# Small transposes taken in row halves, between the scores of the two ranks, in an fp32 mixture-of-experts attention kernel

## The diff under test

The four small transposes are done as transposes of 64 rows by 128 columns, the two row halves into two banks (`ps_m` and `ps_v`, which become one tensor of two banks), and ScalarE's copy puts the halves side by side. They stand between the scores of rank 0 and those of rank 1. The waits for their source and for both banks stand in the middle of rank 0's scores. ScalarE copies them before rank 0's first exponential, not after it. VectorE evacuates V between the two maxima of rank 1. In cycle 4 the logits are issued ahead of the V projection, and VectorE adds their bias after the first maximum of rank 1; Q and K wait for that.

```diff
+            def transpose_rows(src, done, n=2):
+                for j in range(n):
+                    for o in HALVES:
+                        last = pe.transpose((ps_m, ps_v)[o // 64][:, j * 64:(j + 1) * 64], src[o:o + 64, j * 128:(j + 1) * 128],
+                                            ident[o:o + 64, o:o + 64])
+                last.then_inc(s[done], 1)
+            def small_rows_wait(b, p, q2, q1, n):
+                if q1 is not None and p == 0:
+                    pe.wait_ge(s["xn_ready"], 2 * q1 + 2)
+                elif q2 is not None and p == 2:
+                    pe.wait_ge(s["xn2_ready"], 2 * q2 + 2)
+                elif q2 is not None and p == 4:
+                    pe.wait_ge(s["hrb_ready"], 2 * q2 + 2)
+                elif q2 is not None and p == 5:
+                    pe.wait_ge(s["goh_ready"], q2 + 1)
+                else:
+                    return
+                ps_m_free(b, p, q2, q1)
+                ps_v_emptied(n)
...
-            def scores(n, p):
+            def scores(n, b, p, q2, q1):
...
                     for j in range(2):
+                        if r == 0 and j == 1:
+                            small_rows_wait(b, p, q2, q1, n)
...
                     last.then_inc(s["scores_ready"], 1)
+                    if r == 0:
+                        small_rows(p, q2, q1)
...
                 if exists(n + 1):
                     ps_m_free(b, p, q2, q1)
-                if q1 is not None and p == 0:
-                    normed_t(q1)
-                if q2 is not None and p == 2:
-                    routed_t(q2)
+                    small_rows_read(p, q2, q1)
                 if q2 is not None and p == 4:
-                    router_hidden_t(q2)
-                if q2 is not None and p == 5:
-                    choices_t(q2)
+                    logits(q2)
...
                     v_proj((p + 1) % PAIRS)
-                    small_m_free(p, q2, q1)
+                    if q2 is not None and p == 4:
+                        pe.wait_ge(s["lg_ready"], q2 + 1)
                     qk_proj((p + 1) % PAIRS)
...
-                if q2 is not None and p == 4:
-                    logits(q2)
                 if p == 4 and exists(n - PAIRS):
-                    if q2 is not None:
-                        pe.wait_ge(s["lg_ready"], q2 + 1)
                     project(b - 1)
# ScalarE
-                exp(n, p, 0, 0)
                 if q1 is not None and p == 0:
                     normed_t(q1)
...
-                for c in range(1, 4):
+                for c in range(4):
                     exp(n, p, 0, c)
# VectorE
                 maxes(n, p, 0)
-                maxes(n, p, 1)
+                maxes(n, p, 1, (0,))
+                if q2 is not None and p == 4:
+                    logits(q2)
+                if exists(n + 1):
+                    v_evac(n + 1, (p + 1) % PAIRS)
+                maxes(n, p, 1, (1,))
...
                 if exists(n + 1):
-                    v_evac(n + 1, (p + 1) % PAIRS)
                     q_evac(n + 1, (p + 1) % PAIRS, b if p + 1 < PAIRS else b + 1)
```

More of the change, by code:

```diff
@@ L140, in xlstm_moe_attention, with row_halves, from_halves @@
         ps_t = [ps_tt[:, i * 512:(i + 1) * 512] for i in range(2)]
-        ps_v = ps("ps_v", [128, 512])
-        ps_m = ps("ps_m", [128, 512])
+        ps_mv = ps("ps_mv", [128, 1024])
+        ps_m, ps_v = ps_mv[:, 0:512], ps_mv[:, 512:1024]
         small_m = ps_m[:, 0:T]
+        def row_halves(tab, n=2):
+            return tab[:, 0:n * 128].rearrange("p (j o q) -> p o j q", o=2, q=64)
+        def from_halves(n=2):
+            return ps_mv[:, :].rearrange("p (o c) -> p o c", o=2)[:, :, 0:n * 64].rearrange("p o (j q) -> p o j q", q=64)
         names = """x_in x_first x_next w_in w_first w_small kb_ready zero ident_ready consts b_ready tail_zero expand_ready
@@ L311, in _, with normed_t @@
             act.wait_ge(s["b_ready"], 3)
-            def normed_t(q, bank=small_m):
+            def normed_t(q, bank=None):
                 act.wait_ge(s["xn_ps"], q + 1)
-                act.activation(x_nT[:, :], bank[:, 0:T], ACT.Copy).then_inc(s["xnT_ready"], 1)
+                dst = row_halves(x_nT) if bank is None else x_nT[:, :]
+                src = from_halves() if bank is None else bank[:, 0:T]
+                act.activation(dst, src, ACT.Copy).then_inc(s["xnT_ready"], 1)
             def forget_input(q):
@@ L337, in hidden_tokens, with routed_t, router_hidden_t @@
                 act.activation(h_tok[:, :], bank[:, 0:T], ACT.Copy).then_inc(s["htok_ready"], 1)
-            def routed_t(q, bank=small_m):
+            def routed_t(q, bank=None):
                 act.wait_ge(s["xn2_ps"], q + 1)
-                act.activation(x_hT[:, :], bank[:, 0:T], ACT.Copy).then_inc(s["xhT_ready"], 1)
-            def router_hidden_t(q, bank=small_m):
+                dst = row_halves(x_hT) if bank is None else x_hT[:, :]
+                src = from_halves() if bank is None else bank[:, 0:T]
+                act.activation(dst, src, ACT.Copy).then_inc(s["xhT_ready"], 1)
+            def router_hidden_t(q, bank=None):
                 act.wait_ge(s["hrT_ps"], q + 1)
-                act.activation(hr_T[:, :], bank[:, 0:128], ACT.Relu).then_inc(s["hrT_ready"], 1)
+                dst = row_halves(hr_T, 1) if bank is None else hr_T[:, :]
+                src = from_halves(1) if bank is None else bank[:, 0:128]
+                act.activation(dst, src, ACT.Relu).then_inc(s["hrT_ready"], 1)
             def gate_exp(q):
@@ L349, in gate_exp, with choices_t, dst @@
                 act.activation(ediff[:, :], diff[:, :], ACT.Exp).then_inc(s["ediff_ready"], 1)
-            def choices_t(q, bank=small_m):
+            def choices_t(q, bank=None):
+                def dst(tab):
+                    return row_halves(tab) if bank is None else tab[:, :]
+                src = from_halves() if bank is None else bank[:, 0:T]
                 act.wait_ge(s["goh_ps"], q + 1)
-                act.activation(ohT[:, :], bank[:, 0:T], ACT.Copy).then_inc(s["ohT_ready"], 1)
+                act.activation(dst(ohT), src, ACT.Copy).then_inc(s["ohT_ready"], 1)
                 if not (isinstance(q, int) and q == 0):
                     act.wait_ge(s["gcur_ready"], q)
-                act.activation(g_T[:, :], bank[:, 0:T], ACT.Copy).then_inc(s["gT_ready"], 1)
+                act.activation(dst(g_T), src, ACT.Copy).then_inc(s["gT_ready"], 1)
             def exp(n, p, r, c):
@@ L637, in v_evac, with maxes @@
                                   over_tiles(v_b[:, p * 128:(p + 1) * 128]), ALU.add).then_inc(s["v_ready"], 1)
-            def maxes(n, p, r):
+            def maxes(n, p, r, heads=(0, 1)):
                 u = 2 * (p % 4) + r
-                dve.wait_ge(s["scores_ready"], 2 * n + r + 1)
-                for h in range(2):
+                if heads[0] == 0:
+                    dve.wait_ge(s["scores_ready"], 2 * n + r + 1)
+                for h in heads:
                     dve.tensor_reduce(negmax[:, u * 4 + 2 * h:u * 4 + 2 * h + 2],
@@ L819, in transpose2, with small_rows @@
                 last.then_inc(s[done], 1)
+            def transpose_rows(src, done, n=2):
[17 more added lines that the diff above has]
+                ps_v_emptied(n)
+            def small_rows(p, q2, q1):
+                if q1 is not None and p == 0:
+                    transpose_rows(x_n, "xn_ps")
+                if q2 is not None and p == 2:
+                    transpose_rows(x_n2, "xn2_ps")
+                if q2 is not None and p == 4:
+                    transpose_rows(hr_b, "hrT_ps", 1)
+                if q2 is not None and p == 5:
+                    transpose_rows(goh, "goh_ps")
             def normed_t(q, bank=small_m):
@@ L955, in ps_m_free @@
                     pe.wait_ge(s["hr_ready"], q2 + 1)
-                if p == 5 and q2 is not None:
-                    pe.wait_ge(s["lg_ready"], q2 + 1)
                 if p == 5 and not (isinstance(b, int) and b == 0):
@@ L968, in ps_v_emptied, with small_rows_read @@
                     pe.wait_ge(s["v_ready"], n + 1)
-            def small_m_free(p, q2, q1):
+            def small_rows_read(p, q2, q1):
                 if p == 0 and q1 is not None:
@@ L988, in cycle @@
                     to_keys(n - 3, (p - 3) % PAIRS, 0)
-                scores(n, p)
+                scores(n, b, p, q2, q1)
                 if exists(n - 3):
@@ L1017, in cycle @@
                     values(n - 4, (p - 4) % PAIRS, n + 2 if exists(n + 1) else n + 1)
-                if p == 4 or (q1 is not None and p in (0, 1, 7)) or (q2 is not None and p in (2, 5)):
+                if (p == 4 and exists(n - PAIRS)) or (q1 is not None and p in (0, 1, 7)) or (q2 is not None and p in (2, 5)):
                     pe.wait_ge(s["k_ready"], n + 2)
```

## The program it belongs to

```python
x = x + recurrent(layernorm(x))          # gates, scans over the tokens, RMS norm
y = layernorm(x)
h = relu(layernorm(y @ rW1.T + rb1) * ln_g + ln_b)
probs = softmax(h @ rW2.T + rb2); tp, ti = top_k(probs, 2); tp = tp / tp.sum(-1)
for each expert e with gate g[token, e]:
    q, k, v = y @ qw.T + qb, y @ kw.T + kb, y @ vw.T + vb
    p = softmax(q k^T / sqrt(8))         # 16 heads, 256 x 256
    out += ((p v) @ ow.T + ob) * g
x = x + out
```

## Where the time went without the edit

| what | value |
|---|---|
| time, median of 3 runs | 1057.14 us (1056.84 to 1058.39) |
| profiled execution, its own time | 1053.08 us |
| span of its trace | 1051.3 us |
| TensorE busy (matmul) | 988.8 us, 94% |
| VectorE busy | 903.1 us, 86% |
| ScalarE busy | 795.6 us, 76% |
| GpSimd busy | 674.7 us, 64% |
| chain that ended last | TensorE 71%, VectorE 19%, issue 6%, ScalarE 2% |

### Its profile

One profiled execution on the slowest core, in us unless ns is written; L12 is line 12 of the kernel. 1 busy time (PEld: TensorE's weight loads), 2 busy tenths in 40 slices (PEclk: granted clock), 3 DMA queues, 4 the chain that ended last, 5 costly groups with the idle time before them and its releaser, 6 DMA issues.

```text
span 1051.3 us, 33941 instructions
## 1 busy us (share of the span) xinstructions
PE 988.8 (94%) x12488; PEld 722.1 (69%) x12488; DVE 903.1 (86%) x2339; ACT 795.6 (76%) x2566; POOL 674.7 (64%) x767
## 2 busy tenths in 40 slices
PE   3679999999999999999999999999999999999997
PEld 2456776776777676776777767776677777777775
DVE  6798998989989898998989889898998988888762
ACT  2477868688786868878687786868878687887874
POOL 2166667667675676667676666676767666666765
PEclk8698999999999999999999999999999999999999
DMA  5000000000000000000000000000000000000000
GB/s 198 1 2 2 2 7 0 5 0 0 5 0 5 0 0 5 0 5 0 5 0 0 5 0 5 0 5 0 0 5 0 5 2 2 7 2 7 1 7 6
DMA packets 9503, 7.94 MB, mean 8 GB/s; under 512 B 1896, under 2 KB 8176, under 8 KB 9456
## 3 DMA queue, kind: packets, MB, share of 16 engines
q1 hardware_dynamic: 9024, 7.04, 2.0%
q10 hardware_dynamic: 432, 0.26, 0.1%
HBM read 5.20 MB, written 2.10 MB: 7 GB/s over the span
## 4 chain that ended last, share of the span: by engine, by line
PE 71%; DVE 19%; issue 6%; ACT 2%; POOL 1%; DMA 0%; DVEq 0%; POOLq 0%; ACTq 0%
PE ps_m L812 22%; PE ps_v L918 18%; PE ps_s L888 18%; PE ps_t L904 10%; DVE negmax L643 7%; PE ps_v L812 3%; DVE q_m L626 2%; DVE k_m L631 1%; DVE v_m L636 1%; DVE rdn L509 1%; DVE run_c L513 1%; DVE o_m L662 1%; DVE x_n L476 1%; DVE run_m L493 1%; DVE hr_b L563 1%
## 5 line engine op out<-in xcount | busy, mean ns | idle before, releaser
L232 POOL TENSOR_TENSOR prob<-prob,fac 128x512 f32<-128x512 f32 x512 | 516.3, 1040 | 250.7 <-DVE fac L656 249.3
L362 ACT ACTIVATE prob<-ps_s,negmax 128x256 f32<-128x256 f32 x1024 | 475.0, 491 | 112.2 <-DVE negmax L643 112.2
L643 DVE TENSOR_REDUCE negmax<-ps_s 128x2 f32<-128x512 f32 x512 | 317.2, 681 | 38.9 <-PE ps_s L888 38.8
L370 ACT ACTIVATE probT<-ps_t 128x1024 f32<-128x1024 f32 x256 | 264.9, 1035 | 73.3 <-PE ps_t L904 69.1
L888 PE MATMUL ps_s<-k_m,q_m 64*128 64x256 f32 x2048 | 271.4, 397 | 1.6 <-DVE q_m L626 0.9
L918 PE MATMUL ps_v<-probT,v_m 128*64 128x256 f32 x2048 | 255.7, 386 | 9.9 <-DVE v_m L636 9.5
L362 ACT ACTIVATION_READ_ACCUMULATOR prob<-ps_s,negmax 128x1 f32 x1024 | 229.2, 224 | 0.0
L918 PEld LDWEIGHTS ps_v<-probT,v_m 128*64 128x64 f32 x2048 | 137.2, 137 | 119.0 <-DVE v_m L636 45.7
L888 PEld LDWEIGHTS ps_s<-k_m,q_m 64*128 64x128 f32 x2048 | 179.9, 188 | 49.9 <-issue 18.7
L904 PEld LDWEIGHTS ps_t<-ident,prob 64*128 64x128 f32 x4096 | 164.3, 139 | 44.4 <-issue 34.7
L904 PE MATMUL ps_t<-ident,prob 64*128 64x64 f32 x4096 | 178.7, 225 | 2.1 <-ACT probT L370 2.1
(11 more groups left out here) (134 smaller groups left out, 825.1 us busy)
## 6 DMA issues: line engine op xcount, KB each, us to landing
out<-xs SPq DMA_DIRECT2D x16, 128.0 KB, 1.8
xs<-in_x SPq DMA_DIRECT2D x1, 640.0 KB, 9.0
q_w<-in_qW SPq DMA_DIRECT2D x1, 512.0 KB, 4.9
k_w<-in_kW SPq DMA_DIRECT2D x1, 512.0 KB, 5.7
v_w<-in_vW SPq DMA_DIRECT2D x1, 512.0 KB, 6.5
v_b<-in_vb SPq DMA_DIRECT2D x1, 512.0 KB, 7.4
o_w<-in_oW SPq DMA_DIRECT2D x1, 512.0 KB, 7.9
w_gates<-in_W ACTq DMA_DIRECT2D x1, 256.0 KB, 3.2
```

Of the source, the lines that this page charges most:

```text
L232: pool.tensor_tensor(pr, pr, bc(fac[:, u * 4 + 2 * h:u * 4 + 2 * h + 2], T), ALU.mult).then_inc(s["scaled_ready"], 1)
L362: act.activation(prob[u][:, c * T:(c + 1) * T], ps_s[r][:, c * T:(c + 1) * T], ACT.Exp, bias=negmax[:, u * 4 + c:u * 4 + c + 1], accum_out ...
L370: act.activation(dst, ps_tt[:, :].rearrange("p (o i q) -> p o i q", o=2, q=64), ACT.Copy).then_inc(s["pT_ready"], 1)
L643: dve.tensor_reduce(negmax[:, u * 4 + 2 * h:u * 4 + 2 * h + 2], ps_s[r][:, h * 512:(h + 1) * 512].rearrange("p (c k) -> p c k", c=2), AX.X ...
```

## On the chip

The changed kernel takes 1077.41 us (median of 4 runs, 1075.93 to 1077.81), the kernel before 1056.99 us beside it; the ratio is 1.02 with a 95% interval of 1.0163 to 1.0238. The prediction was 1038 us.

A forecast was written before the change was run, and what follows sets the result against it. TensorE was taken to bound the kernel (61.22 of 63 us); 2.0 us gained less 0.5 in cycle 4 gave 1.5 us a sequence, 22 us over some 15, slightly reduced: 1038 us, range 1025 to 1053.

The forecast's parts named there:

- cycles 2 and 5: TensorE there: less transpose work and less waiting for ScalarE's copy, a gain of 0.6 and 0.8 us a sequence.
- The stall of cycle 4: TensorE stands 1.9 us inside rank 0's scores until VectorE empties ps_v; the output projection begins about 0.5 us later.
- the shorter transposes: TensorE's small transposes in row halves take about 0.17 us, not 0.66, freeing about 0.5 us in each of cycles 0, 2, 5.
- the hidden copy: ScalarE's copy hides behind rank 1's scores and transposes, removing TensorE waits of 0.32 us in cycle 5, 0.1 in cycle 2.
- Cycle 0: A 0.6 us gain from transposes and a removed wait; ScalarE's late hidden-token copy causes a new wait, offsetting cycle 7's gain.
- The V evacuation: Evacuating V earlier on VectorE can gain 0.4 us in cycle 7, expected to be taken back at cycle 0's new wait.
- The way to the other side: Cycle 4's stall passes on fully, early waits in cycles 0, 2, 5 cost 1.3 us: 1065 us; chance of slower 0.17.

## Review

### Why the prediction was wrong

The forecast was 1038 us, a gain of 1.5 us a sequence; the kernel takes 1077.41 us and loses 2.4 us a sequence.

**The main cause.** In cycle 4 TensorE now stops in the middle of rank 0's scores until VectorE, late from the router's moments and the scans, has emptied `ps_v`. It stands idle for 2.15 us and then gets a granted clock of 0.54 for 3.72 us. With cycle 4 alone put back (its transposes and its logits) the kernel took 1053.49 us instead of 1077.41, and a sequence 63.06 us instead of 65.08. Of these 23.9 us 17.0 are the clock: with 1.5 us of matmuls whose result is thrown away put into that wait, and nothing else changed, the clock stayed at 1.00, a sequence took 63.56 us, and the kernel 1060.38 us.

**The steps that failed.** Cycle by cycle, a sequence of the changed kernel is 3.9 us longer than the forecast. The larger part, 2.3 us, lies in cycles 2 and 5, where the forecast put the new wait for VectorE at nothing; 1.7 us lies in cycle 4, where it left out the clock (1.5 us of them); 0.35 us in cycles 0 and 1; and cycles 3 and 6 give 0.4 us back.

Cycle lengths from the timelines, from one rank 0 transposes' start to the next, in us (cycles 0 and 1 together). The columns are the kernel before; the kernel before with nothing but V's evacuation moved between rank 1's maxima; the changed kernel with cycle 4 put back; the changed kernel with the extra matmuls in cycle 4's wait; the changed kernel; and what the forecast gave for it against the kernel before:

| cycle | before | V evacuation alone | cycle 4 put back | wait of cycle 4 filled | changed | forecast of the change |
|---|---|---|---|---|---|---|
| 0 + 1 | 15.40 | 15.40 | 15.15 | 15.13 | 15.15 | -0.6 |
| 2 | 7.47 | 7.46 | 8.07 | 8.08 | 8.08 | -0.6 |
| 3 | 6.43 | 6.22 | 6.23 | 6.23 | 6.22 | 0 |
| 4 | 12.09 | 12.07 | 12.07 | 12.78 | 14.31 | +0.5 |
| 5 | 7.63 | 7.64 | 8.09 | 7.85 | 7.90 | -0.8 |
| 6 | 6.43 | 6.23 | 6.25 | 6.24 | 6.24 | 0 |
| 7 | 7.26 | 7.26 | 7.24 | 7.25 | 7.24 | 0 |

- **The stall of cycle 4 was right, its price was not.** A stand of 1.9 us was forecast and 2.15 us came; the output projection was to begin 0.5 us later, and with the clock up it begins 0.7 us later (8.75 us after the cycle's start against 8.01). The forecast followed the order of work at full clock and did not ask what a stand of that length does to the clock: another 1.5 us (8.75 to 10.28). The 8.75 us were measured twice, in a sequence of the changed kernel whose clock stayed up after the same stand, and with the wait filled. No run parts the 0.7 us into the stand and the earlier logits. The Trainium skill ("TensorE: Matmul & The Clock Gate", Part 1: The HAM clock gate) says that the array's clock is gated by how busy the engine has lately been, and that the lower level is its default. On the first point the traces agree: 0.54 after the idle 2.15 us, and 1.00 with most of them filled; the second no run here shows.
- **Cycles 2 and 5 are the step that failed in kind.** The forecast gave them 0.6 and 0.8 us of gain from the shorter transposes and the hidden copy, and asked where VectorE is only in cycle 4. In the changed kernel VectorE comes from the forget gates' reciprocals in cycle 2 and ends the emptying of `ps_v` so late that TensorE stands 1.31 us; in cycle 5 it comes from the gates of the experts and reads the finished output out of `ps_m` so late that TensorE stands 1.13 us. The trace of the kernel before has the same VectorE at the same places:

```profile
492.11 2.17 PE L888 MATMUL ps_s<-k_m,q_m 64*128 64x256 f32 x16
...
495.19 0.61 PE L812 MATMUL ps_v<-v_w,x_cur 128*64 128x128 f32 x8
```
```profile
492.96 0.69 DVE L662 TENSOR_TENSOR o_m<-ps_v,mask 128x512 f32<-128x512 f32 x1
...
519.38 0.41 DVE L666 TENSOR_TENSOR xs<-ps_m,xs 128x256 f32 x1
```

  It ends these at 493.65 and 519.79. The half of rank 0's scores ahead of the new wait takes 0.65 us, so TensorE would be there at 492.76 in cycle 2 and, its scores beginning at 518.10, at 518.75 in cycle 5: 0.9 and 1.0 us of standing could be read from the old trace. The old kernel asked for the two banks only after rank 1's scores and transposes (495.19 and 520.59), when they were free. So the cycles lost 0.6 and 0.3 us, 2.3 us a sequence away from the forecast together. With cycle 4 put back these two are all that separates the kernel (63.06 us a sequence) from the kernel before with only the V evacuation moved (62.28), less 0.25 us gained in cycles 0 and 1. Neither of the two was put back by itself, so what each costs is read from the cycle lengths.
- **Cycle 0 was right in direction.** The forecast had a gain of 0.6 us there and a new wait for ScalarE's copy of the hidden tokens. The wait came, 0.29 us, and the gain of cycles 0 and 1 is 0.25 and not 0.6 us.
- **The shorter transposes are real.** In row halves a group of four takes about 0.3 us of overlapping records, and scores follow 0.12 us after its start (507.81 to 507.93), where the old form held TensorE for 0.5 (the next instructions start at 521.08 after 520.59). TensorE's busy time fell from 61.22 us in 63 to 59.52 in 64.5. The work saved was off the chain once VectorE ended the waits.
- **The V evacuation was undervalued.** The forecast expected 0.4 us in cycle 7, taken back at the new wait of cycle 0. The gain came in cycles 3 and 6, 0.2 us each; with this alone the kernel before takes 1044.09 us, a ratio of 0.9896 (in the profile 5.1 of the 10.6 us gained lie in the sequences, the rest at the start and the end). So the new order of VectorE is by itself no part of the loss; VectorE's lateness at the new waits is.
- **The way to the other side was named, without the clock**: it had the stall of cycle 4 passed on in full and the early waits of cycles 0, 2 and 5 costing 1.3 us together, 1065 us. With cycle 4's wait filled, which comes nearest to that case, the kernel took 1060.38 us; the clock brought it to 1077.41.

### What to carry to other kernels

Before moving a wait ahead in an engine's stream, look up for every semaphore in it when its producer ends in the old trace, in each of the places where the wait will stand, and not only in the one that looks dangerous: a buffer that is free "in the same cycle" was here free 1 to 2 us too late. A wait that stops the engine in the middle of an operand for the late producer also stops that producer, which then waits for the rest of the operand (1.23 us of VectorE in cycle 4). And a stand of TensorE is priced with the clock behind it: here a stand of 2.15 us made the cycle 0.7 us longer at full clock and another 1.5 us by the lower one, so filling such a wait can pay even with work whose result is thrown away.

### What was not expected of the hardware

- The granted clock fell behind single stands of TensorE of 2.15 us (to 0.54 over the 3.72 us that follow) and, with the wait one matmul later, of 1.72 us (0.67 over the first 2.70 us; there it fell about 1 us after TensorE had gone on), in sequences of which TensorE is busy 59.52 of 64.50 us and 61.14 of 64.50; it was back at 1.00 while TensorE went on working. After stands of 1.31 and 1.13 us in other cycles the matmuls ran at full speed. After two of the 13 stands of 2.15 us, and three of the 13 of 1.72 us, the clock stayed up; why stays open.
- Putting 1.5 us of useless matmuls into a stand made the kernel 17 us faster (1077.41 to 1060.38).
- A wait between the two score matmuls of a half, which read different halves of 64 rows, saved next to nothing (64.90 against 65.08 us a sequence), though it stood 0.4 us shorter: in cycle 2 the rest took 2.13 us against 2.16.
- In cycle 5 three products of 128x16 elements take 2.94 us of VectorE ahead of its late reading of `ps_m` (two in 1.98 us, one in 0.96), where the shortest of the same lines take 0.17 us in the same trace. GpSimd multiplies probabilities meanwhile; that this is the cause is not shown.
